# Second layer: products of two taps, a DMA that adds, low parts on GpSimd, statistics on ScalarE

## Time and profile before

| | |
|---|---|
| time, median of 3 runs | 2384.11 us (2383.74 to 2451.59) |
| the profiled execution, its own time | 2384.42 us |
| its span, slowest core | 2382.6 us (all cores 2377.3 to 2382.6, granted clock 0.886 to 0.889) |
| second layer in the span | about 1758 us to 2050 us |
| 1850 to 1950 us: busy PE, DVE, ACT, POOL | 98.63, 95.16, 26.77, 91.93 us of 100 |
| there: granted TensorE clock, DMA share | 0.97, 0.00 |
| VectorE's update, its low part of the kernels, its low part of the columns, its statistics | 739, 757, 679, 680 ns, each once a tile |
| ScalarE's window, high part of the kernels, high part of the columns | 1032, 687, 598 ns, each once a tile |

### The profile page before, as it was taken

How to read it: one execution, slowest core, us unless ns; L and a number is a source line. 1 busy time by engine, 2 the same in 40 slices (tenths; PEclk the granted TensorE clock), 3 DMA queues, 4 the chain that set the end, 5 groups by cost and what they waited for, 6 DMA issues and landing times.

```text
span 2382.6 us, 23949 instructions; the slowest of 8 cores (2377.3 to 2382.6 us)
## 1 busy us (share of the span) xinstructions
PE 1800.5 (76%) x6990; PEld 820.7 (34%) x6990; DVE 2219.6 (93%) x2218; ACT 1416.8 (59%) x2337; POOL 2028.6 (85%) x658
## 2 busy tenths in 40 slices
PE   4577777677777767777776777777479999799888
PEld 1122222222222222222222222222135555598776
DVE  4799999999999999999999999999979999799866
ACT  1666776777677777666777776676532222365433
POOL 1599999999999999999999999999959899665465
PEclk9788888888888888888888888888799999899999
DMA  5777776677777666777766677776610000000001
GB/s 166 122 116 108 116 120 100 102 114 120 107 112 125 99 102 114 118 108 115 121 101 101 110 122 108 111 126 101 105 42 1 0 0 1 1 13 13 12 27 45
DMA packets 121570, 205.31 MB, mean 86 GB/s; under 512 B 21728, under 2 KB 27104, under 8 KB 120544
## 3 DMA queue, kind: packets, MB, share of 16 engines
q1 hardware_dynamic: 120960, 203.18, 51.8%
q10 hardware_dynamic: 480, 0.60, 0.2%
HBM read 12.86 MB, written 4.19 MB: 7 GB/s over the span
## 4 chain that ended last, share of the span: by engine, by line
POOL 25%; issue 16%; PE 15%; DVE 15%; ACT 13%; SPq 9%; DMA 6%; ACTq 0%; POOLq 0%; DVEq 0%
PE bank L445 15%; POOL arena L1121 14%; SPq L372 9%; DVE arena L1309 5%; POOL over L1140 5%; DMA arena<-arena 5%; ACT bank L803 3%; DVE arena L1321 3%; POOL over L1143 3%; DVE v_part L1451 2%; ACT L882 1%; POOL over L1146 1%; ACT bank L885 1%; ACT arena L897 1%; ACT L808 1%
## 5 line engine op out<-in xcount | busy, mean ns | idle before, releaser
L1309 DVE TENSOR_TENSOR_SCAN arena<-bank,state,arena 128x512 f32<-128x512 f32 x1024 | 1224.9, 1259 | 3.3 <-ACT bank L803 2.0
L1121 POOL TENSOR_TENSOR arena<-arena 128x2048 f32<-128x2048 f32 x254 | 1145.0, 4538 | 3.1 <-DMA arena<-arena 3.1
L803 ACT ACTIVATE bank<-arena,small 128x512 f32<-128x512 f32 x1024 | 699.5, 688 | 417.6 <-DVE arena L1309 413.5
L445 PE MATMUL bank<-arena,w_early 128*128 128x512 f32 x960 | 544.3, 691 | 60.6 <-ACT arena L860 37.1
L1131 POOL TENSOR_TENSOR arena<-arena 128x2048 f32<-128x2048 f32 x96 | 433.9, 4519 | 85.8 <-ACT state L789 85.8
L445 PE MATMUL bank<-arena,w_c 128*128 128x512 f32 x704 | 394.2, 695 | 120.8 <-DVE arena L1329 120.3
L445 PE MATMUL bank<-arena,small 128*32 128x512 f32 x2048 | 294.2, 670 | 216.6 <-DVE arena L1321 207.5
L1321 DVE TENSOR_TENSOR arena<-arena,bank 128x2048 f32<-128x2048 f32 x159 | 359.8, 2263 | 14.3 <-PE bank L445 14.2
L445 PEld LDWEIGHTS bank<-arena,w_early 128*128 128x128 f32 x960 | 196.8, 220 | 415.9 <-issue 371.1
L445 PEld LDWEIGHTS bank<-arena,w_c 128*128 128x128 f32 x704 | 154.1, 224 | 316.2 <-issue 163.2
L445 PE MATMUL bank<-v_part,w_hl 128*128 128x256 f32 x1728 | 226.4, 291 | 13.9 <-DVE v_part L1451 13.7
(11 more groups left out here) (148 smaller groups left out, 1903.3 us busy)
## 6 DMA issues: line engine op xcount, KB each, us to landing
arena<-arena SPq DMA_DIRECT2D x512, 256.0 KB, 4.7
arena<-arena SPq DMA_DIRECT2D x764, 64.0 KB, 4.0
xres<-in_x SPq DMA_DIRECT2D x7, 1024.0 KB, 16.7
out<-arena SPq DMA_DIRECT2D x16, 256.0 KB, 2.0
arena<-over SPq DMA_DIRECT2D x32, 64.0 KB
arena<-in_w SPq DMA_DIRECT2D x2, 576.0 KB, 5.5
xres<-in_x SPq DMA_DIRECT2D x2, 512.0 KB, 25.0
arena<-in_conv_rows SPq DMA_DIRECT2D x1, 512.0 KB, 25.6
```

Of the source, the lines that this page charges most:

```text
L445: return pe.matmul(dst, lhs, rhs, start=start, stop=stop)
L803: act.activation(da_ps[i % DA_BANKS][:, :], delta_rep[h][:, d, :], ACT.Exp, scale=a_neg[:, QUADS * k + d:QUADS * k + d + 1]).then_inc(S["d ...
L1121: pool.tensor_tensor(chain[q % X_BUFS], du_rep[h], b_sb[g].unsqueeze(1).broadcast_to([C, QUADS, T]), ALU.mult).then_inc(S["drive_ready"], 1)
L1309: dve.tensor_tensor_scan(x, da_ps[i % DA_BANKS][:, :], x, state[:, QUADS * k + d:QUADS * k + d + 1], ALU.mult, ALU.add).then_inc(S["scan_r ...
```

```diff
@@ -47,12 +47,13 @@
 KERNELS = 4 * TAPS
 MODES = 16
 RING = 2
-BC_BANKS = 4
+SLOTS = 2
+TAP_PAIRS = (0, 2, 4, 6, 8)
+TAP_OPS = len(TAP_PAIRS)
 SMALL = 128 + DS
 X_PARTS = (2048,) * 7 + (1024,) * 2
 WINS1, W2_AT, W3_AT = 3, 6, 6
 TURN_LAG, DFT_LAG, TURNED_LAG, KEEP_LAG = 1, 2, 3, 4
-BY_COLUMNS_AT, LOW_AT, JOIN_AT, REST_AT = (4, 5, 6), 0, (1, 3), 6
 PADW = W + 2
 LN_EXP = "natural_log_exp_and_others"
 SILU = "silu_and_others"
...
@@ -250,7 +251,8 @@
         fw, fh, rot = take(2 * MODES), take(12 * MODES), take(2 * T)
         rot_cos, rot_sin = rot[:, 0:T], rot[:, T:2 * T]
         win = [take(6 * PADW).rearrange("p (r w) -> p r w", r=6) for _ in range(2)]
-        out_buf = [take(T) for _ in range(2)]
+        out_both = take(2 * T)
+        out_buf = [out_both[:, T * k:T * (k + 1)] for k in range(2)]
         over = take(2 * T)
         gated = [over[:, T * k:T * (k + 1)] for k in range(2)]
         win.append(over[:, 0:6 * PADW].rearrange("p (r w) -> p r w", r=6))
@@ -263,10 +265,12 @@
         for w, mid in zip((w2, w3), w_mid):
             outer = w.rearrange("p (y x) o -> p x y o", x=3)
             w_parts.append([outer[:, 0], outer[:, 2], mid[:, 0:3, :], mid[:, 3:6, :]])
+        pair_sum = [v.rearrange("p (k t) -> p k t", k=2) for v in (dft_flat[:, 2048:2048 + 2 * T], out_both)]
         dft_wt = dft_flat.rearrange("p (f c) -> p f c", f=2 * MODES)
         cross, cross_pool = gated
         lower_half = take(1)
         mid2 = take(ROWS * PAIRS).rearrange("p (r j) -> p r j", r=ROWS)
+        col_kept, kern_kept = take(T), take(T)
         o_t = take(T).rearrange("p (j k) -> p j k", j=4)
         ta = [take(32) for _ in range(2)]
         low = [take(C) for _ in range(2)]
...
@@ -357,7 +362,7 @@
         def _(sp):
 
             sp.sem_inc(S["x1_upd"], RING)
-            sp.sem_inc(S["prod1_ready"], BC_BANKS)
+            sp.sem_inc(S["prod1_ready"], SLOTS)
             at = 0
             for k, n in enumerate(X_PARTS):
                 sp.dma_start(xres[:, W + at:W + at + n], io["x"][:, at:at + n]).then_inc(x_first[k], 16)
...
@@ -612,15 +617,19 @@
 
             def pointwise(t, p):
                 pe.wait_ge(S["x1_upd"], t + 1)
-                mm(bank[p][:, :], w_pw[:, :], prods[p][:, TAPS - 1, :], stop=False)
-                pe.wait_ge(S["sump_ready"], t + 1)
-                mm(bank[p][:, :], w_pw[:, :], prods[p][:, 0, :], start=False).then_inc(S["pw_ready"], 1)
+                pe.wait_ge(S["tail_sum"], t + 1)
+                mm(bank[p], w_pw[:, :], prods[p][:, TAPS - 1, :]).then_inc(S["pw_ready"], 1)
+
+
+            def pointwise_taps(t, p, j):
+                for k in range(TAP_PAIRS[j], min(TAP_PAIRS[j] + 2, TAPS)):
+                    pointwise_tap(t, p, k)
 
 
             def pointwise_tap(t, p, k):
                 if k == 0:
                     pe.wait_ge(S["x1_upd"], t + 1)
-                pe.wait_ge(S["prod1_ready"], TAPS * t + k + 1 + BC_BANKS)
+                pe.wait_ge(S["prod1_ready"], TAP_OPS * t + k // 2 + 1 + SLOTS)
                 m = mm(bank[p][:, :], w_pw[:, :], prods[p][:, k, :], start=(k == 0), stop=(k == TAPS - 1))
                 if k == TAPS - 1:
                     m.then_inc(S["pw_ready"], 1)
@@ -634,24 +643,40 @@
                 by_columns(1, ky)
 
 
+            def spread_taps(t, p, j):
+                k, g = TAP_PAIRS[j], TAP_OPS * t + j
+                pe.wait_ge(S["prod1_ready"], g + 1)
+                for i in range(k, min(k + 2, TAPS)):
+                    m = mm(bank[4 + 2 * (g % SLOTS) + i - k], tap_sel[:, i, :], hl[p][:, :])
+                m.then_inc(S["bc_ready"], 1)
+
             def tile1(t, p, seen, left):
-                for k in range(TAPS):
-                    if k == 0:
-                        pe.wait_ge(S["kl_ready"], t + 1)
-
-                    pe.wait_ge(S["prod1_ready"], TAPS * t + k + 1)
-                    mm(bank[4 + (TAPS * t + k) % BC_BANKS][:, :], tap_sel[:, k, :], hl[p][:, :]).then_inc(S["bc_ready"], 1)
-                    if not left and k >= BC_BANKS:
-                        pointwise_tap(t, p, k - BC_BANKS)
-                    if left and k in JOIN_AT:
-                        join_columns(t + 1, JOIN_AT.index(k))
-                    if left == 2 and k in BY_COLUMNS_AT:
-                        by_columns(t + 2, BY_COLUMNS_AT.index(k))
-                if seen:
-                    pointwise(t - 1, 1 - p)
+                pe.wait_ge(S["kl_ready"], t + 1)
+                spread_taps(t, p, 0)
+                if left:
+                    join_columns(t + 1, 0)
+                spread_taps(t, p, 1)
+                if left:
+                    join_columns(t + 1, 1)
+                    spread_taps(t, p, 2)
+                if seen == 2:
+                    pointwise(t - 2, p)
+                if not left:
+                    spread_taps(t, p, 2)
+                spread_taps(t, p, 3)
+                if left == 2:
+                    by_columns(t + 2, 0)
+                if not left:
+                    pointwise_taps(t, p, 0)
+                spread_taps(t, p, 4)
+                if left == 2:
+                    by_columns(t + 2, 1)
+                    by_columns(t + 2, 2)
             tiles(tile1)
-            for k in range(TAPS - BC_BANKS, TAPS):
-                pointwise_tap(TILES - 1, 1, k)
+            for j in (1, 2, 3):
+                pointwise_taps(TILES - 1, 1, j)
+            pointwise(TILES - 2, 0)
+            pointwise_taps(TILES - 1, 1, 4)
 
             group_norm(2)
             pe.wait_ge(S["late_in"], LATE)
...
@@ -924,6 +949,18 @@
             act.activation(win[0][:, 0, 1:W + 1], ident, ACT.Copy, scale=0.0)
             group_norm(1)
 
+            squares = [dft_flat[:, lo:lo + T] for lo in (3072, 3584)]
+
+            def keep_squares1(t):
+                act.wait_ge(S["x1_upd"], t + 1 + RING)
+                if t == 0:
+                    act.wait_ge(S["neg_ready"], 4)
+                    act.wait_ge(S["mv_ready"], 2)
+                if t >= 2:
+                    act.wait_ge(S["stats_done"], 2 * TILES + t - 1)
+                act.activation(squares[t % 2], px(t), ACT.Square, bias=neg_mean,
+                               accum_out=tile_sums[:, 1, t:t + 1]).then_inc(S["stats_done"], 1)
+
 
             def high_columns(t):
                 act.wait_ge(S["bycol_ps"], t + 1)
@@ -934,6 +971,17 @@
                 act.wait_ge(S["kern_ready"], t + 1)
                 act.activation(hl[p][:, :], bank[3][:, :], ACT.Identity, bias=b_kg).then_inc(S["kh_ready"], 1)
 
+
+            def keep_columns(t):
+                if t >= 2:
+                    act.wait_ge(S["bylow_ready"], t)
+                act.activation(col_kept, bank[2], ACT.Copy).then_inc(S["col_kept"], 1)
+
+            def keep_kernels(t):
+                if t >= 2:
+                    act.wait_ge(S["kl_ready"], t)
+                act.activation(kern_kept[64:128, :], bank[3][64:128, :], ACT.Identity,
+                               bias=b_kg[64:128, :]).then_inc(S["kern_kept"], 1)
 
             def fill_window(dst, t, skip_first=False):
                 first, last = int(t == 0), WIN_ROWS - int(t == TILES - 1)
...
@@ -965,9 +1014,15 @@
                     act.activation(w_half[0], w2, ACT.Copy, scale=0.5).then_inc(S["w_halved"], 1)
                 if left:
                     high_kernels(t + 1, 1 - p)
+                    keep_kernels(t + 1)
+                if t >= 3:
+                    keep_squares1(t - 3)
                 if left == 2:
                     high_columns(t + 2)
+                    keep_columns(t + 2)
             tiles(tile1)
+
+            keep_squares1(TILES - 3)
 
             def round_weights(parts):
                 for c, w in enumerate(parts):
@@ -975,8 +1030,10 @@
                 a.then_inc(S["w_rounded"], 1)
 
             act.wait_ge(S["w_mixed"], 3)
-            act.wait_ge(S["bc_ready"], TAPS * TILES)
+            act.wait_ge(S["bc_ready"], TAP_OPS * TILES)
             round_weights(w_parts[0])
+            for t in range(TILES - 2, TILES):
+                keep_squares1(t)
             group_norm(2)
             def window2(t, p):
                 if t == 0:
@@ -1132,19 +1189,43 @@
                                        ALU.mult).then_inc(S["pprod_ready"], 1)
 
 
+            def low_columns(t):
+                pool.wait_ge(S["byhigh_ready"], t + 1)
+                pool.wait_ge(S["kl_ready"], t)
+                pool.wait_ge(S["col_kept"], t)
+                pool.tensor_tensor(by_column[1][:, :, 1:W + 1], col_kept.rearrange("p (r w) -> p r w", r=ROWS),
+                                   by_column[0][:, :, 1:W + 1].bitcast(F32), ALU.subtract).then_inc(S["bylow_ready"], 1)
+
+            def rest(t, p):
+                pool.wait_ge(S["kh_ready"], t + 1)
+                if t >= 2:
+                    pool.wait_ge(S["addp_done"], t - 1)
+                pool.wait_ge(S["bylow_ready"], t + 1)
+                pool.wait_ge(S["kern_kept"], t)
```

(133 more changed lines are left out.)

## The result

| | time | ratio to before |
|---|---|---|
| before, beside it | 2384.11 us, median of 3 runs (2383.74 to 2388.29) | |
| after | 2454.84 us, median of 4 runs (2453.43 to 2459.49) | 1.0295, 95% interval 1.0272 to 1.0317 |

What follows compares the result with a forecast made beforehand. GpSimd bounds the second layer at 8.52 us a tile; waiting for the adding DMA makes it about 11 us, with 30 tiles some 70 to 90 us more, less 2 us: 2455 us, between 2345 and 2540.

Steps and rivals of the forecast that it cites:

- What bounds the kernel before: Second layer: GpSimd's sums alone form the chain of waits, next tile's beginning 8.52 us later, with VectorE close behind.
- The DMA's time: GpSimd's adding DMA of 1 MB: about 4.3 us as a plain copy, 5 to 9 us with the addition, 7 likeliest.
- The sum of the loop: GpSimd's tile in the second layer: issue about 1 us, DMA's time, plus 3.7 us; about 11 us.
- The end of the layer: End of the second layer, where the aggregation and two statistics go: 2 us less.
- VectorE: Second layer's tile: nine taps and the addition some 6.8 us, with the update about 7.5 us at most.
- The strongest way to the other side: Addition free, issue hidden, DMA under 3 us: GpSimd's 7.2 us of work sets the tile, 30 x 1.3 us less, 2343 us.

## Why the prediction was right, and which of its terms were off

The prediction was 2455 us, slower, because a DMA that adds 1 MB stands in GpSimd's loop. The kernel took 2454.84 us. The main cause is that one: the adding DMA takes 7.0 us from issue to landing, GpSimd waits for it in every tile, and the tile goes from 8.74 to 10.88 us. Put alone into the kernel before, with nothing else of the change, and waited for in the same tile, the DMA made it 2459.15 us, where that kernel takes 2384.11 us. Taken out of the kernel after (products 4 to 7 then missing from the sum), it left 2377.67 us. As a plain copy of the same bytes it left 2389.72 us, in one run. The mechanism was right; that the number is met to 0.2 us is luck, as the terms below show.

- What bounds the kernel before. The prediction said GpSimd, at 8.52 us a tile, with VectorE close behind. In the rows that it read (1900 to 1920 us), the chain of waits holds nothing but GpSimd's sums, so GpSimd was right; over the whole layer a tile took 8.74 us, so the size was 0.22 us short.
- The DMA's time. The prediction took 4.3 us for a plain copy, from a 256 KB store that lands after 2.0 us and the best rate of the trace, 350 GB/s; and 7 us with the addition, because it also reads what it adds to. Measured: 4.8 us copied, 7.0 us added. The addition about halves the rate, 175 GB/s in most slices against 350 to 400. That the addition makes the DMA longer was argued and held; that it would be 7 us was a pick from 5 to 9 with no row behind it, and meeting it was luck. The Trainium skill's page "SBUF — State Buffer", section "The DMA setup-cost knee (why "@ 1 MiB" ≠ asymptote)", has a fixed part of about 2 us for any DMA; the runs here agree, since 512 KB added took 4.5 us and 1 MB took 7.0 us, which leaves 2.0 us at no bytes if the landing grows in a straight line.
- The sum of the loop. The prediction added up the issue of the DMA (1 us), the DMA, GpSimd's next sum and its low part of the kernels (3.7 us together). Here was a slip: the time to landing already holds the issue, which took 0.87 us, so 1 + 7 + 3.7 us would have been 11.7 us, and the text rounded it to about 11. Without the double count it is 7.0 + 2.4 + 1.26 us and 0.2 us of waits and hops, the 10.88 us that were measured. Unrounded, its own terms give 30 x (11.7 - 8.52) = 95 us, less 2, and so about 2477 us. The rounding is what saved the number.
- The end of the layer. The prediction took off 2 us for the statistics that VectorE no longer takes there. From VectorE's last product to the next layer's first low parts it took 16.1 us before (2043.60 + 0.69 to 2060.36) and 15.6 us after (2116.86 + 0.69 to 2133.12), so 0.5 us came back. This term was too large. VectorE's work on the statistics is gone there, but it waits 2.2 us for TensorE before its last two updates, where it waited 0.8 us before.
- VectorE. The prediction gave it at most 7.5 us a tile. Its pairs took 1218 ns and its update 742, but the new addition took 1.6 us instead of 0.68 in most tiles, so the tile's work is 4 x 1.22 + 0.69 + 1.6 + 0.74 = 7.9 us. It didn't set the time, as VectorE waited 26.5 us of 100 for TensorE. In the timelines below, of GpSimd and of VectorE, the addition (L1501) begins while GpSimd's low part (L1196) runs, and ends 0.6 us after it.

```profile
1910.99 1.16 POOL L1196 TENSOR_TENSOR v_part<-arena,v_part 128x512 fp32r<-128x512 f32 x1
```

```profile
1910.10 1.22 DVE L1485 TENSOR_TENSOR over<-psum,arena 128x1024 f32<-128x1024 f32 x1 [3.35 <-PE psum L450]
1911.24 1.47 DVE L1501 TENSOR_TENSOR over<-over,arena 128x512 f32<-128x512 f32 x1
```

- On the same point, the Trainium skill's page "SBUF — State Buffer", section "SBUF: two separate sides", says that an operation of VectorE with two SBUF inputs and one of GpSimd that reads SBUF shut each other out for a whole instruction. The trace agrees: this addition is VectorE's only operation a tile with both inputs in SBUF, it took 679 ns at its shortest (at the end of the layer, with no GpSimd operation beside it) and 1650 at the median, and its product of one tap and its update, which read PSUM, kept their 685 and 742 ns.
- The strongest way to the other side. The prediction said that a cheap DMA would leave GpSimd's 7.2 us of work as the tile, and 2343 us. That doesn't hold. With no DMA at all a tile took 8.07 us and the kernel 2377.67 us (ratio to before 0.998, 0.9954 to 1.0005); the layer was 12 us shorter than before, not 39. The chain of waits of that kernel runs through a second loop, TensorE 5.57 us, ScalarE's high part of the columns and its copy 1.1 us, GpSimd's low part of the columns 1.18 us. In it each engine waits for the one before, so the work that the change takes off VectorE doesn't all shorten the tile: VectorE waited for TensorE there too, 10.4 us of 100. The prediction had no term for this loop; that it sets the tile there is read from the chain, and no run took it apart.

What the runs leave open is whether a DMA split in two, with its first half issued earlier, would bring the kernel under 2384 us; it wasn't tried. The one other order that was run, with GpSimd's low part of the kernels ahead of the sum, took 2427.3 to 2446.4 us and so gave back part of the loss and no more.

## What to carry to other kernels

A DMA in place of an engine's work pays only if the engine has something else to do until the DMA lands: here it had 2.4 us of other work and waited another 3.8 us a tile. Count it as latency: take from the trace the time to landing, add what the same queue does between that wait and the next issue, and compare the sum with the tile. And when the slowest loop is relieved, ask which loop through other engines comes next before promising the difference: here even the kernel without the DMA, with four products missing, was only 12 us shorter in this layer than the kernel before, where 39 us had been reckoned.

## What the runs showed of the hardware

- A DMA that adds inside SBUF runs at about half the rate of one that copies, here issued by GpSimd on fp32: 1 MB landed after 7.0 us added and 4.8 us copied, 175 GB/s against 350 to 400 GB/s in most slices.
- Its issue takes longer too: GpSimd was held for 868 ns by the adding DMA at 1 MB and 867 ns at 512 KB, and for 568 ns by the copying one at 1 MB.
- One VectorE product over two PSUM banks (1024 elements, 1218 ns) costs 0.14 us less than two over 512 (680 ns each) by their durations. In a row the gain is smaller still: two single products took 1.28 us together in the kernel before, and three pairs 3.60 us, 1.20 us each, in the one after.
